# Ten features instead of nine looked up by one-hot products, in a recommendation tower on one core

**Profiler page.** The page is one execution under the profiler, slowest core; times in us unless marked ns, Lnnn a source line. Parts: engine busy times, 40 slices in busy tenths (PEclk is TensorE's granted clock), DMA queues, the critical chain, the costliest instruction groups (busy, mean ns, idle before and its releaser), DMA issues.

```text
span 384.9 us, 14149 instructions
## 1 busy us (share of the span) xinstructions
PE 335.4 (87%) x6056; PEld 301.3 (78%) x6056; DVE 196.3 (51%) x591; ACT 184.8 (48%) x226; POOL 262.9 (68%) x280
## 2 busy tenths in 40 slices
PE   0465589799899997999999999999799999986887
PEld 0465578799788986989888988889698988875776
DVE  2687689668713881258714972297324981102000
ACT  1364335575625662455635663466235662545222
POOL 6777777777777777777777777777777777770000
PEclk9998899999999998999999999999899999999799
DMA  5999656435852559326742566246622543243210
GB/s 138 239 242 252 137 140 168 94 99 144 146 112 63 127 131 112 91 74 148 143 107 69 137 137 127 64 115 146 138 60 71 134 118 76 68 95 71 54 26 2
DMA packets 58562, 44.43 MB, mean 115 GB/s; under 512 B 37123, under 2 KB 52419, under 8 KB 58504
## 3 DMA queue, kind: packets, MB, share of 16 engines
q1 hardware_dynamic: 48172, 25.46, 32.4%
q0 software_dynamic: 8704, 17.84, 18.2%
q10 hardware_dynamic: 1628, 0.26, 0.4%
HBM read 37.78 MB, written 5.76 MB: 113 GB/s over the span
## 4 chain that ended last, share of the span: by engine, by line
PE 47%; DMA 16%; POOL 13%; issue 9%; SPq 7%; ACT 5%; DVE 1%; ACTq 0%; POOLq 0%
PE psL L637 17%; POOL rows L267 13%; PE psM L717 10%; DMA pairs<-products 6%; PE psG L687 6%; DMA products<-gram 6%; PE psM L724 6%; PE psM L713 4%; DMA rows<-in_tbl,index 4%; PE psT L660 4%; SPq L218 3%; SPq L233 3%; ACT vec L444 3%; ACT gram L444 1%; PE psM L729 1%
## 5 line engine op out<-in xcount | busy, mean ns | idle before, releaser
L267 POOL DMA_INDIRECT rows<-in_tbl,index x272 | 261.9, 963 | 83.8 <-issue 80.2
L583 DVE TENSOR_SCALAR onehot<-wanted,row_of 125x256 fp32r<-125x256 int32 x576 | 181.8, 385 | 135.3 <-PE psL L637 129.0
L637 PE MATMUL psL<-onehot,table_hi 125*128 125x256 f32 x576 | 150.8, 299 | 13.5 <-issue 8.4
L637 PE MATMUL psL<-onehot,table_lo 125*128 125x256 f32 x576 | 143.3, 286 | 0.0
L637 PEld LDWEIGHTS psL<-onehot,table_hi 125*128 125x128 f32 x576 | 112.0, 194 | 16.9 <-issue 8.8
L637 PEld LDWEIGHTS psL<-onehot,table_lo 125*128 125x128 f32 x576 | 112.0, 195 | 0.3 <-issue 0.2
L444 ACT ACTIVATE vec<-psT 128x512 f32<-128x512 f32 (+1 forms) x78 | 87.5, 1121 | 44.0 <-PE psT L660 43.3
L444 ACT ACTIVATE vec<-psL 128x512 f32<-128x512 f32 (+1 forms) x40 | 44.3, 1108 | 51.0 <-PE psL L637 50.0
L687 PEld LDWEIGHTS psG<-vec 128*27 128x27 f32 x4096 | 46.7, 106 | 22.2 <-issue 17.4
L660 PE MATMUL psT<-ident,rows 128*128 128x128 f32 x288 | 45.5, 277 | 20.5 <-DMA rows<-in_tbl,index 18.2
L687 PE MATMUL psG<-vec 128*27 128x26 f32 x4096 | 55.7, 194 | 6.7 <-issue 4.8
(11 more groups left out here) (21 smaller groups left out, 56.5 us busy)
## 6 DMA issues: line engine op xcount, KB each, us to landing
wanted<-in_small_ids SPq DMA_DIRECT2D x32, 256.0 KB
rows<-in_tbl,index POOLq DMA_INDIRECT x272
products<-gram SPq DMA_DIRECT2D x24, 175.5 KB
vec<-in_tbl SPq DMA_DIRECT2D x9, 448.0 KB
pairs<-products SPq DMA_DIRECT2D x18, 104.0 KB
products<-gram SPq DMA_DIRECT2D x14, 87.8 KB
rows<-in_r_dense_features SPq DMA_DIRECT2D x16, 64.0 KB
wanted<-in_small_ids SPq DMA_DIRECT2D x8, 128.0 KB
```

The source lines that it names most:

```text
L267: pool.indirect_dma_start(out=rows[q][:, v * D:(v + 1) * D], out_offset=None, in_=tables[GATHERED[v]], in_offset=bass.IndirectOffsetOnAxis ...
L583: last = dve.tensor_scalar(onehot[:, c % RING, k, f, :], wanted[0:KP, slot, f, :], row_of[0:KP, o:o + 1], None, ALU.is_equal)
L637: last = pe.matmul(psL[bank][:, f * CHUNK:(f + 1) * CHUNK], part[:, 2 * pair + f, o * D:(o + 1) * D], onehot[:, c % RING, k, f, :], start= ...
```

**Timings so far.**

| what | value |
|---|---|
| median of 3 runs | 386.95 us (384.98 to 387.23) |
| profiled execution | 386.78 us, span 384.9 us |
| TensorE (PE) busy | 335.4 us, 87% of the span |
| GpSimd (POOL) busy | 262.9 us, 68% |
| VectorE (DVE) busy | 196.3 us, 51% |
| ScalarE (ACT) busy | 184.8 us, 48% |
| chain that ended last | PE 47%, DMA 16%, POOL 13%, issue 9% |

**Task.**

```python
e = jnp.stack([tbl_0[ids[:, 0]], tbl_1[ids[:, 1]], ..., tbl_25[ids[:, 25]]], axis=1)   # (2048, 26, 128)
sd = jnp.einsum('bfd,bd->bf', e, dense)
ss = jnp.einsum('bfd,bgd->bfg', e, e)
pairs = ss[:, iu, ju]                                  # iu, ju: upper triangle, 325 pairs
z = jnp.concatenate([dense, sd, pairs, dense], axis=1) # 607 columns
h = jnp.maximum(z @ W_top1 + b_top1, 0.0)              # 512
h = jnp.maximum(h @ W_top2 + b_top2, 0.0)              # 256
y = h @ W_top3                                         # 1
```

**Change tried.** One more 1000-row feature goes over from the gathers to the one-hot look-ups, so that the fifth pair has two features and the fifth group of transposes holds the dense vector alone. The ring of one-hot parts has two places instead of four. Nine table loads instead of six can be in flight. ScalarE also copies each upper part into PSUM, and VectorE subtracts from there. The layers of the second last chunk's second half stand between the last transposes, and ScalarE issues the last loads during the layers of the last chunk's first half.

```diff
--- before.py
+++ after.py
@@ -4,7 +4,7 @@
 
 FEATURES = 26
 SMALL_ROWS = 1000
-SMALL = 9
+SMALL = 10
 
 
 def vector_order(table_rows):
@@ -71,7 +71,7 @@
 
     KC = 2
     CS = KS // KC
-    RING = 4
+    RING = 2
     TILES = pair_tiles()
     KT, KR = len(TILES), len(TILES[0])
     H1 = w_top1.shape[1]
@@ -150,25 +150,33 @@
         y = hid1[0:1, J2, :]
 
 
-        STAGES = 6
+
         RAW = KS * D
-        staged = [vec[1][:, n * RAW:(n + 1) * RAW] for n in range(STAGES)]
+        staged = [vec[1][:, n * RAW:(n + 1) * RAW] for n in range(6)]
+        staged += [gram[u][:, :, :].rearrange("p w g -> p (w g)")[:, 0:RAW] for u in range(2)]
+        staged += [hid1[:, :, :].rearrange("p j n -> p (j n)")]
+        STAGES = len(staged)
         w1a, w1b = staged[SMALL % STAGES][:, 0:H1], staged[SMALL % STAGES][:, H1:2 * H1]
 
         psT = [pb(f"psT{i}", [P, 512]) for i in range(BANKS)]
         psL = [pb(f"psL{i}", [P, 512]) for i in range(BANKS)]
-        psG = [pb(f"psG{i}", [P, 512]) for i in range(2)]
-        psM = [pb(f"psM{i}", [P, 2, CHUNK]) for i in range(2)]
+        two_psG = pb("psG", [P, 2, 512])
+        two_psM = pb("psM", [P, 2, 2, CHUNK])
+        psG = [two_psG[:, i, :] for i in range(2)]
+        psM = [two_psM[:, i, :, :] for i in range(2)]
+
+        upper_parts = [two_psG[:, :, :].rearrange("p i n -> p (i n)"),
+                       two_psM[:, :, :, :].rearrange("p i k n -> p (i k n)")]
 
         ident_zero = sem("ident_zero")
         constants_ready = sem("constants_ready")
-        products_clear = sem("products_clear")
         w_loaded = sem("w_loaded")
         wd_ready = sem("wd_ready")
         ones_ready = sem("ones_ready")
         last_ones_ready = sem("last_ones_ready")
         staged_ready = [sem(f"staged_ready{n}") for n in range(STAGES)]
         hi_ready = sem("hi_ready")
+        upper_ready = sem("upper_ready")
         lo_ready = sem("lo_ready")
         wanted_ready = [sem(f"wanted_ready{i}") for i in range(WANTED_SLOTS)]
         onehot_ready = sem("onehot_ready")
@@ -516,26 +524,33 @@
                         batch(m, u, 0, h // 2)
                     mlp(m - 1, h, 0)
 
-                for t in range(0, NT, 2):
-                    copy_transposes(m, u, 1, t)
+                for t in range(NT):
+                    if t % 2 == 0:
+                        copy_transposes(m, u, 1, t)
+                    if t < MLP_FILLS:
+                        mlp(m - 1, t, 1)
                 for g in range(BATCHES):
                     batch(m, u, 1, g)
 
                 act.wait_ge(gram_copied, BATCHES * Q * (m + 1))
                 store_blocks(act, m, u, 1, range(S // 2, S), half_stored[half(m, 1)])
-                for h in range(MLP_FILLS):
-                    mlp(m - 1, h, 1)
-                act.wait_ge(half_stored[half(m, 1)], 16 * STORES)
-                act.wait_ge(last_ones_ready, 1)
-                load_blocks(act, m, 1, ACT_BLOCKS, half_loaded[half(m, 1)])
                 for q in range(Q):
                     for h in range(MLP_FILLS):
+                        if q == 0 and h == 2:
+                            act.wait_ge(half_stored[half(m, 1)], 16 * STORES)
+                            act.wait_ge(last_ones_ready, 1)
+                            load_blocks(act, m, 1, ACT_BLOCKS, half_loaded[half(m, 1)])
                         mlp(m, h, q)
 
             def upper(i):
 
                 act.wait_ge(staged_ready[i % STAGES], 32 * (i // STAGES + 1))
                 copy(table_hi[:, i, :], staged[i % STAGES][0:KP, :]).then_inc(hi_ready, 1)
+                act.wait_ge(hi_ready, i + 1)
+                if i >= 2:
+
+                    act.wait_ge(lo_ready, i - 1)
+                copy(upper_parts[i % 2][0:KP, :], table_hi[:, i, :].bitcast(fp32)).then_inc(upper_ready, 1)
 
             for i in range(2):
                 upper(i)
@@ -557,8 +572,8 @@
             def split(i):
 
                 dve.wait_ge(staged_ready[i % STAGES], 32 * (i // STAGES + 1))
-                dve.wait_ge(hi_ready, i + 1)
-                dve.tensor_tensor(table_lo[:, i, :], staged[i % STAGES][0:KP, :], table_hi[:, i, :].bitcast(fp32),
+                dve.wait_ge(upper_ready, i + 1)
+                dve.tensor_tensor(table_lo[:, i, :], staged[i % STAGES][0:KP, :], upper_parts[i % 2][0:KP, :],
                                   ALU.subtract).then_inc(lo_ready, 1)
 
             def onehots(m, pair, parts):
@@ -584,9 +599,6 @@
                                                      row_of[0:KP, o:o + 1], None, ALU.is_equal)
                     last.then_inc(onehot_ready, 1)
 
-            for i in range(2):
-                clear = dve.memset(psG[i][:, :], 0.0)
-            clear.then_inc(products_clear, 1)
             dve.wait_ge(constants_ready, 2)
             for pair in range(NPAIRS):
                 onehots(0, pair, range(0, RING))
@@ -676,7 +688,8 @@
                 if piece * PIECE % BATCH == 0:
                     if isinstance(m, int) and m == 0 and q == 0:
                         if g == 0:
-                            pe.wait_ge(products_clear, 1)
+
+                            pe.wait_ge(lo_ready, SMALL)
                     else:
 
                         pe.wait_ge(gram_copied, BATCHES * (Q * m + q) + g - 1)
@@ -748,9 +761,11 @@
                     mlp(m - 1, 1 - u, h, 0)
                 for t in range(NT):
                     transposes(m, u, 1, t)
+                    if t < MLP_FILLS:
+                        mlp(m - 1, 1 - u, t, 1)
                 for piece in range(PIECES):
                     products_of(m, u, 1, piece)
-                for n, v, q in ((m - 1, 1 - u, 1), (m, u, 0), (m, u, 1)):
+                for n, v, q in ((m, u, 0), (m, u, 1)):
                     for h in range(MLP_FILLS):
                         mlp(n, v, h, q)
```

**After the run.** New time over old: 1.0602, so slower.

| | before | after |
|---|---|---|
| median of 4 runs | 386.01 us | 409.38 us (407.52 to 410.97) |
| ratio | | 1.0602 (95% interval 1.0553 to 1.0651) |
| profiled execution | 386.78 us, span 384.9 us | 408.65 us, span 406.4 us |

The account below looks back on a forecast made before the run. It took GpSimd's gathers and TensorE to run level in the steady steps, with only TensorE's idle time to win. 387 + 6.5 (steps) + 2 (start) + 0 (end) = 395.5 us; it said 394, range 382 to 403.

Parts of the forecast that it names:

- the ring only at the start: Start: with two places, one-hots of four operations, 1.5 us, move behind the splits; earlier table loads win a part back.
- The steps: Seven steady steps: 11.5 us of added TensorE work less 5 us of recovered idle time, so 6.5 us longer.
- 11.5 us more look-up work: Steps: 16 more look-up matmuls per chunk, 1.9 us, less about 0.25 us for two dropped transposes, over seven steps.
- The two stretches that it read: Steps: TensorE idle 0.7 to 2.9 us of 40 in two profiled stretches, taken as about 10 us over the steps.
- I take half: Steps: of about 10 us TensorE idle time, 5 us is recovered; some waits for rows or returning pairs.
- The start: Start: second feature of fifth pair, PSUM copy and later one-hots, partly offset by earlier table loads; 2 us longer.
- some 2 us for this feature: Start: the fifth pair gaining its second feature adds some 2 us.
- The end: End: moved layers fill TensorE's copy waits but delay the last store and load; loads go sooner; net 0 us.
- ScalarE's part of the last loads: End: ScalarE's share can go with SyncE's at 367.21, 2 us sooner.
- the moved layers: End: half a chunk's layers, about 7 us, go ahead of the last products and delay the store and load they covered.
- The other side: Whole kernel: GpSimd's pace causes all step idle, 10 us return, end and start each win some 5: 379 us; faster by over 1%: 0.18.

**Why the prediction was right in its side and wrong in its size.**

It forecast 394 us (382 to 403; its terms add up to 395.5), slower than the 386 to 387 before, and 409.4 came: a third of the loss was seen.

**The main cause: two places in the ring of one-hot parts.** With four places put back in the changed kernel, ten features and all, the median was 394.55 us against 409.38: the small ring is 14.8 of the 23.4 us. (To make the room, this kernel does not keep the lower parts of two features and reads those of two others in their place, by the same instructions.) The prediction had the ring only at the start, as one-hots that move behind the splitting of the tables, and its term for the steps held nothing for it; that is the step that failed. VectorE makes one-hots for half of the span, so it looked idle enough. But its spare time lies where TensorE does layers, and the look-ups come in bunches. Twice in a step the look-ups of two half pairs (16 matmuls each) follow each other with only one transpose between them. With four places the one-hots of the second half pair are ready 2.8 us or more before their look-ups start; with two places VectorE must first wait until TensorE has read a place, has them ready only 0.05 to 0.15 us before, and TensorE waits: 4.97 us instead of 4.07 at one such place, 4.84 instead of 4.07 at the other. By the traces the first step is 3.4 us, the six later ones 6.5 us and the start 1.5 us longer with two places than with four; the trace with four is of the slowest of its four executions, so these parts are less than the 14.8 us of the medians. The Trainium skill ("Perfetto Trace Analysis", section "Optimization Strategy") says that the same gap, coming back over a stretch on the engine that should be full, can mean too few buffers; the trace agrees, with one-hots in the chain at these two places, which took 9.1 to 9.6 us together in each of six steps, and 7.7 us with no one-hot in the chain once the ring had four places.

**The steps: near in number, wrong in reason.** Forecast: 11.5 us more look-up work in seven steps, half of about 10 us of idle time won back, 6.5 us longer. (The two stretches that it read, 0.73 and 2.87 us idle of 40, come to nearer 13 us over the steps.) Measured: 10.1 us longer. With four places and ten features the seven steps took 283.4 us against 283.2 before, so with four places the tenth feature costs the steps nothing that these traces show. Before, GpSimd gathered without a break, and 34 gathers of 1.25 us make the 42.4 us of a later step; a piece of the chain before (start us, us, what):

```profile
204.79 0.94 POOL rows L267
205.73 0.30 issue
206.04 0.95 POOL rows L267
```

With 2 of 34 gathers gone, TensorE's idle time came back: between 110 and 340 us it was busy 221.62 of 230 us before and 229.43 with ten features and four places. That GpSimd's pace was behind all of this idle time is argued from these numbers; the records before put TensorE's waits in the steps down to pairs on their way back (4.2 us) and to gathered rows (3.3 us). "I take half" was too little, and the steps' growth is the ring. The ring and the tenth feature strengthen each other: with nine features a two-place ring cost 0.7 us in the six later steps, since TensorE's waits for one-hots (3.7 us) hid behind GpSimd's pace; with ten TensorE sets the pace (GpSimd waits 20 us for it, 2.4 before), and the halves of the fifth pair have 16 matmuls, not 8.

**The start: 9.5 us, forecast 2.** This is the largest single miss in one stretch, and most of it belongs to the tenth feature: with ten features and four places the start was still 8.0 us longer, with nine features and everything else changed 1.7 (in the fastest of four executions). The start is a chain without slack, one pair after the other: look-ups, one-hots, two subtractions, look-ups. The chain after, from one pair to the next (start us, us, what):

```profile
42.18 1.32 DVE onehot L598 x4
43.51 2.27 DVE table_lo L576 x2
45.78 0.09 issue
45.87 5.50 PE psL L649 x24
...
52.67 1.32 DVE onehot L598 x4
54.00 2.27 DVE table_lo L576 x2
56.26 0.09 issue
56.35 3.77 PE psL L649 x16
```

The fifth pair's second feature puts a second subtraction (1.13 us), two more one-hots (0.7 us) and 16 more matmuls on it. The forecast had some 2 us for this feature, about its 16 matmuls at the pitch of the steady steps, 0.117 us, and nothing for its subtraction and one-hots. And here most matmuls start 0.213 us apart: TensorE stands more than 3 us between pairs and then runs most of the look-ups at the lower of its two clocks (1.2 GHz). The granted clock of the stretch from 31 to 56 us stands behind the busy times; before, after, and with ten features and four places:

```profile
31.00:56.00 25.00, 16.03 (x103) 15.30 (x104) 18.45 (x46) 8.83 (x10) 19.52 (x19) 0.86 0.72 168
```

```profile
31.00:56.00 25.00, 14.65 (x78) 13.96 (x76) 18.74 (x45) 13.96 (x15) 18.91 (x21) 0.70 0.74 180
```

```profile
31.00:56.00 25.00, 15.18 (x78) 14.55 (x77) 18.66 (x44) 13.94 (x15) 18.90 (x21) 0.70 0.80 178
```

Of the start's look-ups 53 of 160 had the slow pitch before, 104 of 176 after, and 116 of 176 with ten features and four places; 50 more at 0.1 us each are an estimate of at most 5 us of the 9.5. Why the clock falls one pair earlier with ten features (0.70 in this stretch in all three traces with ten, 0.86 in all three with nine) was not tried, and stays open; the waits between the first four pairs are not longer (3.9 to 4.2 us after, 4.0 to 5.0 before, from the start of one pair's last look-up to the next pair's first). The Trainium skill ("TensorE: Matmul & The Clock Gate", section "Wait — 56ns, not 53.3ns?") gives a pitch of N ÷ 1.2 GHz at the low clock and N ÷ 2.4 GHz plus about 2.5 ns at the high one, by which an estimate for these 256 columns is 213 and 109 ns; the trace agrees at the low clock and shows 117 ns at the high one.

**The end: 1.8 us longer, forecast 0.** ScalarE's part of the last loads was expected 2 us sooner, together with SyncE's: they went 2.1 us apart before and 0.01 us apart after. That the moved layers no longer cover the last store and load was named but not priced. TensorE then waits 4.25 us behind ScalarE, which issues the loads first. With the old order put back the kernel took 407.2 us; its interval overlaps that of the change, so the median alone does not show the cost. In the traces, at about the same mean granted clock of the last step, it took 47.1 us with the new order against 45.3 with the old (0.93 and 0.92), and 47.3 and 48.7 against 45.4 (0.89).

**The other side.** 379 us were named in case all idle time in the steps were GpSimd's pace and came back. With four places it did come back, and yet there was no gain: the added look-ups used it up, the ring of two then made the steps 9.9 us longer, and the start and the end grew instead of winning some 5 us each.

**What to carry to other kernels.**

When a buffer ring is halved to make room, ask not whether the engine that fills it has time in total, but whether it can still run ahead through the shortest spacing of its reader. Here, by the runs, the ring cost 5.5 us with nine features, where another engine set the pace and hid the waits, and 14.8 with ten, where nothing did. And a start that is a chain from table to table has prices of its own: most matmuls there started 0.213 us apart, not the 0.117 of the steady steps.

**What was not expected of the hardware.**

TensorE's busy share hides short waits: from 110 to 340 us the records make it busy 226.06 of 230 us after and 221.62 of 230 before, although the later steps got 0.9 us longer each and wait for one-hots at two places. The records of look-up matmuls last 0.28 us at a pitch of 0.117, so a gap behind one is mostly covered by its own record; start to start shows it.
